# Stack transfers of queries and keys in steps of their own, and a new order for every engine's steps

## The edit

Three things. `restack`, which brings the stacks of queries and of keys of one group of heads in one step of SyncE's list, gets two steps, one for each, with slots of their own (all engines yield twice so that the lists stay aligned). The numbers of `PLANS` are new in nearly every row, with `restack_a` and `restack_b` four long in place of two; the "warm" rows stay. VectorE's layer norm waits for the normalised tile of the sequence before ahead of writing mean and variance anew. No instruction of the computation and no transfer is added or removed.

```diff
     None: {
-        "load": [-376.8],
+        "load": [-206.3],
-        "restack_a": [-163.8, -118.6],
+        "restack_a": [-400.7, -289.5, -159.6, -62.2],
-        "max_rows0": [-34.3, -29.3, -27, -20.2],
+        "max_rows0": [-33.6, -32.9, -28.8, -21.3],
-        "values_a": [-253.4, -132.8],
+        "values_a": [-335.8, -319.7],
-        "restack_b": [36.6, 153.8],
+        "restack_b": [-69, 127.6, 153.6, 154.7],
...
     0: {
-        "load": [-342.1],
+        "load": [-429.2],
-        "restack_a": [-209.5, -207.4],
+        "restack_a": [-360.8, -238.6, -182.7, -180],
...
     -1: {
-        "finish": [164.1, 172.3, 202.4, 220.2, 238.1, 264.7, 283.8, 303.7, 306.2, 321, 323.6, 340.1, 342.9, 375.7],
+        "finish": [206.1, 211.4, 283.1, 301.1, 309.8, 316.7, 323.9, 332.7, 346, 366, 372.2, 378.1, 400.3, 470.2],
-        "scores_b": [13.5, 13.8, 14.9, 15.6, 21.8, 28.9, 38.2, 46, 55.1, 57.7, 64.6, 71.6, 73.1, 80, 83.6, 85.4, 91.8, 98.2],
+        "scores_b": [17.1, 17.5, 18.7, 27.7, 28, 34.3, 36.4, 53.2, 83, 90.9, 101.5, 102.1, 114.8, 131.7, 133.2, 150.9, 152.5, 161.4],
...
             for k in range(GROUPS):
-                yield e.restack(b, k, "a"), [max(at("restack_a")[k], front[-1] + 1, end_a[2] + k)]
+                yield e.restack(b, k, "a"), [max(t, front[-1] + 1, end_a[2] + k) for t in at("restack_a")[2 * k:2 * k + 2]]
...
             for k in range(GROUPS):
-                yield e.restack(b, k, "b"), [max(at("restack_b")[k], back[-1] + 1, of_b - 2 * SLOTS + k)]
+                yield e.restack(b, k, "b"), [max(t, back[-1] + 1, of_b - 2 * SLOTS + k) for t in at("restack_b")[2 * k:2 * k + 2]]
...
                 last.then_inc(S["stats" + n], 1)
                 yield
+                q.wait_ge(S["xn" + n], b)
                 q.wait_ge(S["stats" + n], b + 1)
...
                         eng.dma_start(to[BLK * r:BLK * r + ROWS, GROUP * g:GROUP * g + GROUP, :],
                                       src[:, r, GROUP * g:GROUP * g + GROUP, :]).then_inc(S[f"stacked_{n}{a}{g}"], 16)
-                yield
+                    yield
```

More of the change, by code:

```diff
@@ L38 @@
         "warm": [0, 0, 0, 0, 0, 0, 0, 0, 0, 0, 0, 0, 0, 0, 0, 0, 0, 0, 0, 0, 0, 0],
-        "load": [-376.8],
-        "prepare_front": [-140.7, -140.6, -125.1, -106.6, -97.9, -97.9, -95.8, -91.5, -88.2, -87.9, -84.2, -81.2],
-        "restack_a": [-163.8, -118.6],
-        "row_maxima0": [-65.1, -62.3, -60.7, -59.4, -56, -54.6, -45.9, -41.6, -37],
-        "max_rows0": [-34.3, -29.3, -27, -20.2],
-        "row_maxima1": [-30.9, -27.2, -23.8, -18.8, -17.2, -16.4, -14.1, -10.2, -6.9],
-        "max_rows1": [-6.5, -5.5, -2.6, -1.4],
@@ L46 @@
-        "values_a": [-253.4, -132.8],
-        "middle_front": [36.2, 36.4, 37.3, 41.4, 44.7, 49.9, 53.8, 55, 58.1, 63.6, 65.7, 70.4],
-        "restack_b": [36.6, 153.8],
-        "middle_back": [76.5, 78.2, 80.7, 84.4, 88.3, 88.8, 90.3, 91.2, 93.3, 96, 97.5, 100.4, 101.1, 101.2, 104.5, 105.4, 106.4, 108.8, 109.9, 110.2, 111, 113.4, 113.7, 115.9, 119.2],
-        "values_b": [-442.3, -243.3],
-        "finish": [31.9, 33.5, 36.6, 41.3, 47, 47.6, 50.4, 53.3, 57.9, 58.4, 65.3, 82.7, 86.2, 130.9],
@@ L52 @@
[L52 to L55, removed]
+        "load": [-206.3],
+        "prepare_front": [-143.9, -138.9, -121.3, -106, -99.3, -97.3, -94.3, -89.7, -88.3, -86.8, -84, -82.5],
@@ new lines @@
+        "restack_a": [-400.7, -289.5, -159.6, -62.2],
+        "row_maxima0": [-65, -63.2, -60, -57.8, -57.4, -54.6, -45.4, -40.8, -36.9],
+        "max_rows0": [-33.6, -32.9, -28.8, -21.3],
+        "row_maxima1": [-31.8, -27.9, -23.5, -19.4, -19, -17.1, -14.4, -10.4, -6.7],
+        "max_rows1": [-4.5, -4.4, -3.7, -0.1],
+        "values_a": [-335.8, -319.7],
+        "middle_front": [37.8, 38.5, 39.4, 41.4, 45.9, 49.5, 52.9, 54, 57.9, 63.5, 66.3, 70.6],
+        "restack_b": [-69, 127.6, 153.6, 154.7],
@@ new lines @@
+        "middle_back": [74.4, 74.4, 79.9, 85.4, 86.7, 86.8, 89.7, 90.9, 97.8, 98, 99.2, 101.9, 102.1, 103.2, 104.5, 105.5, 105.8, 109.9, 111.2, 111.8, 112.1, 112.3, 113.5, 114, 115.7],
+        "values_b": [-409.9, -165.5],
+        "finish": [32.7, 33.7, 34.8, 42.1, 46.2, 48.5, 50.6, 52.6, 53, 59.1, 66, 83.4, 85.7, 151.8],
+        "scores_a": [-7, -6.6, -0.1, 0.1, 1.7, 3.9, 7, 7.5, 8.7, 10.7, 11.9, 12.2, 14.4, 17.4, 18, 20.6, 20.9, 21.4],
+        "weigh_a": [-0.1, 6.4, 6.6, 7.6, 8.3, 11.5, 11.8, 13.9, 16.9, 19.9, 20.5, 22.8, 23.4, 25.9, 26.2, 29.3],
@@ L56 @@
+        "scores_b": [-10.3, -8.9, -5.3, -3.6, -3, 0.2, 2.9, 4.2, 6.7, 8.4, 12.4, 12.8, 13.9, 15.9, 18.9, 21.3, 23, 24.2],
+        "weigh_b": [-3.6, 2.4, 2.5, 5.1, 6.6, 8.5, 10, 11.4, 14.6, 19.8, 21.2, 23.7, 23.8, 25.7, 27.1, 30.1],
     },
@@ L58 @@
         "warm": [0, 0, 0, 0, 1, 0, 1, 0, 1, 0, 0, 0, 0, 0, 3, 1, 1, 5, 1, 0, 0, 1],
-        "load": [-342.1],
-        "prepare_front": [-333.9, -330.3, -329.1, -308.8, -299.7, -297.3, -277.9, -262.9, -257.8, -249.9, -245.9, -235.9],
-        "restack_a": [-209.5, -207.4],
-        "row_maxima0": [-229.2, -207.6, -207.4, -197.6, -174.7, -173.5, -149.5, -147.9, -147.1],
-        "max_rows0": [-120.2, -90.9, -69.8, -69.7],
-        "row_maxima1": [-120, -63.7, -62.8, -54.2, -54.1, -47.5, -45.3, -44.5, -44.3],
@@ new lines @@
+        "prepare_front": [-393.1, -387.3, -344.2, -343.4, -336, -329.7, -300.8, -297.6, -282.2, -276.8, -275.7, -273.2],
+        "restack_a": [-360.8, -238.6, -182.7, -180],
+        "row_maxima0": [-259.3, -240.9, -225.1, -220, -175.8, -167.4, -163.6, -161.1, -142.4],
+        "max_rows0": [-108, -99.7, -68.9, -66.9],
+        "row_maxima1": [-75.6, -62.4, -57.7, -56.3, -55.5, -53.6, -50.2, -48.3, -45.6],
+        "max_rows1": [-39.7, -39.5, -31.4, -21.7],
+        "values_a": [-178.6, -80.1],
@@ new lines @@
+        "middle_front": [30.8, 32.7, 37, 40.3, 42, 47, 47, 47.3, 47.8, 49.5, 50.3, 50.5],
+        "restack_b": [-77.3, -53.7, -49.3, 11.8],
+        "middle_back": [53.3, 54.9, 55.6, 57.7, 60.2, 60.9, 61.4, 61.8, 66.5, 67.6, 68.5, 69.7, 70, 71.3, 71.8, 71.9, 72.5, 74, 74.8, 76.2, 77.1, 79.1, 80.2, 82.1, 85.7],
+        "values_b": [-308.2, -58.3],
+        "finish": [35.2, 39.1, 41.4, 51.8, 53.9, 54.9, 62.6, 63.1, 67.4, 71.9, 83.8, 85.9, 86.1, 87.5],
+        "scores_a": [-60.5, -58, -56.4, -51.9, -46.7, -40.1, -35.4, -23.6, -14.7, -10.6, -7.8, 0.1, 3.4, 10, 11.8, 14.6, 16.9, 19.7],
@@ L76 @@
+        "weigh_a": [-48.5, -42.8, -37.2, -24.7, -19.3, -16.9, -16, -10.5, 8.7, 9.8, 14.3, 18, 18.6, 21.8, 25.6, 28.6],
+        "scores_b": [-10.7, -8.2, -4.6, -1.8, 1.3, 6.8, 9.4, 9.4, 11.1, 11.9, 17, 18.4, 18.9, 21.5, 22.1, 25.2, 26.1, 28.3],
+        "weigh_b": [-2.4, 1.2, 4.4, 9.6, 9.9, 13.4, 17.1, 17.7, 20.7, 23, 24.3, 26.3, 26.6, 28.6, 30.5, 31.4],
     },
@@ L78 @@
         "warm": [0, 0, 0, 6, 0, 0, 0, 5, 0, 0, 0, 0, 2, 0, 0, 1, 1, 0, 6, 6, 0, 0],
[L79 to L95, removed]
+        "load": [-108.1],
+        "prepare_front": [-530.7, -498.9, -490.6, -481.3, -479.6, -470.6, -435.6, -426.1, -362.9, -333.9, -326.8, -322.5],
@@ new lines @@
+        "restack_a": [-324, -224.7, -169.7, -148.4],
+        "row_maxima0": [-64.9, -64.3, -59.3, -58.6, -58, -57.1, -57, -55.9, -55.3],
+        "max_rows0": [-48, -47, -45.4, -44.6],
+        "row_maxima1": [-45, -39.4, -36, -35.9, -32.4, -27.8, -26.8, -25.7, -23.7],
+        "max_rows1": [-22.3, -22.2, -4.1, 4.7],
+        "values_a": [-59.4, -33.6],
+        "middle_front": [37.8, 38, 38.1, 41.1, 41.4, 43.3, 46.2, 47.3, 48.9, 50.6, 51.5, 53.2],
+        "restack_b": [-89, -53.8, -36.4, -26.7],
@@ new lines @@
+        "middle_back": [57.5, 57.9, 59, 63.9, 72, 72.9, 74.2, 77.2, 83.2, 83.6, 85.2, 87, 88.3, 88.8, 89.1, 94.1, 99.2, 104.9, 105.1, 106.3, 107.2, 108.2, 109.5, 111.1, 117.6],
+        "values_b": [-152.6, -64.1],
+        "finish": [34.2, 34.6, 35.9, 40.9, 46.5, 53.7, 58.1, 65.4, 81.1, 84.1, 86.4, 94.6, 94.8, 130.8],
+        "scores_a": [-12.4, -3.4, -0.6, 3.3, 4.2, 7, 7.2, 7.2, 10.7, 12.9, 14.2, 15.8, 17.5, 18, 20.4, 20.7, 23.6, 27.2],
+        "weigh_a": [3.3, 5.9, 7.4, 8.4, 8.9, 11.9, 12.9, 15.4, 17, 19.9, 20.1, 24.9, 26.1, 26.2, 29.7, 34.2],
@@ L96 @@
+        "scores_b": [-12.4, -12.2, -9, -5.3, -1.1, -0.4, 1.3, 1.6, 6.2, 11.2, 12.4, 15.9, 16.3, 18.5, 20.4, 23, 23.6, 24.8],
+        "weigh_b": [-1.5, 0, 1.1, 3.9, 7.6, 9.7, 12.8, 13.8, 17, 22.4, 22.6, 23.7, 23.9, 28.7, 32.6, 32.8],
     },
@@ L98 @@
         "warm": [0, 0, 0, 0, 0, 0, 0, 0, 4, 2, 0, 0, 1, 0, 0, 0, 0, 6, 0, 0, 0, 2],
[L99 to L112, removed]
@@ L113 @@
-        "weigh_a": [1.3, 5.5, 5.6, 7.5, 8.7, 9.3, 11.4, 11.7, 13.7, 14.8, 16.1, 18.6, 19.2, 23.4, 26.8, 26.9],
-        "scores_b": [-11.3, -10, -8.2, -4.5, -3.6, -2, 2.8, 4.7, 5.6, 10.1, 10.5, 11.2, 12.9, 15.2, 18.2, 21.3, 24, 25.7],
-        "weigh_b": [-3.3, 3, 3.7, 6.6, 7.5, 8.6, 10.3, 12.7, 17.2, 17.6, 21.1, 25.6, 26.2, 26.3, 28, 28.2],
+        "load": [-143.3],
+        "prepare_front": [-204.1, -179, -148.1, -130.4, -127.9, -125.6, -120.4, -119.9, -118.3, -111.1, -101.1, -98.2],
```

(69 more changed lines are left out.)

## The program it belongs to

```python
x = x + attn_a(layernorm(x))   # q_lat = einsum(q, k_eff); softmax(causal(q_lat @ c_kv / sqrt(8))) @ c_kv, then v_eff
x = x + ffn(layernorm(x))      # sigmoid(xr @ W_r) * (square(relu(xk @ W_k)) @ W_v), xr and xk mix x with x one token back
x = x + attn_b(layernorm(x))   # q, k l2-normalised per head, softmax(causal(8 * q @ k)) @ v, then Wo
x = x + ffn(layernorm(x))
```

## Baseline

| what | value |
|---|---|
| runs, median (lowest to highest) | 1004.73 us (1002.25 to 1009.97) |
| profiled execution: time, and its span | 1004.1 us, 1002.3 us |
| granted TensorE clock, mean | 0.962 |
| TensorE matmul busy | 916.5 us, 91% |
| VectorE busy | 818.2 us, 82% |
| ScalarE busy | 756.7 us, 75% |
| GpSimd busy | 277.2 us, 28% |
| mean busy share of the 16 DMA engines for the main queue | 46.1% |
| chain that ended last | PE 66%, DVE 10%, DMA 9%, ACT 5%, SPq 5%, issue 4% |

### Profiler output for the unedited kernel

One profiled execution on the slowest core, in us unless ns is written; L12 is line 12 of the kernel. 1 busy time (PEld: TensorE's weight loads), 2 busy tenths in 40 slices (PEclk: granted clock), 3 DMA queues, 4 the chain that ended last, 5 costly groups with the idle time before them and its releaser, 6 DMA issues.

```text
span 1002.3 us, 45715 instructions
## 1 busy us (share of the span) xinstructions
PE 916.5 (91%) x20179; PEld 524.5 (52%) x20179; DVE 818.2 (82%) x2053; ACT 756.7 (75%) x978; POOL 277.2 (28%) x261
## 2 busy tenths in 40 slices
PE   3678999999899998999899998989999999999996
PEld 1434455555456554555555554555555455555544
DVE  3888987989788997888898897979899899965634
ACT  2135787888777887788798887879797878898882
POOL 6110332314133141423223141322323131314211
PEclk8679999999899999999999999999999999999999
DMA  5364182657237262554828165381726582234240
GB/s 138 65 144 98 59 187 49 138 157 192 52 104 171 65 170 52 164 118 120 160 66 186 32 188 93 116 165 66 181 54 177 122 188 47 82 62 114 60 107 23
DMA packets 118967, 113.49 MB, mean 113 GB/s; under 512 B 15216, under 2 KB 110576, under 8 KB 118768
## 3 DMA queue, kind: packets, MB, share of 16 engines
q1 hardware_dynamic: 118768, 110.56, 46.1%
HBM read 55.22 MB, written 54.53 MB: 109 GB/s over the span
## 4 chain that ended last, share of the span: by engine, by line
PE 66%; DVE 10%; DMA 9%; ACT 5%; SPq 5%; issue 4%; POOL 1%; POOLq 0%; DVEq 0%; ACTq 0%
PE acc L785 21%; PE pool L767 13%; PE pool L629 12%; PE pool L691 5%; DVE rowmax L1132 5%; DMA stack_qa<-mturned 4%; PE pool L707 3%; PE pool L645 3%; PE pool L740 3%; ACT prob L981 3%; DMA scratch_qb<-parts_q 2%; SPq L1554 2%; PE pool L624 2%; SPq L1575 2%; PE pool L800 1%
## 5 line engine op out<-in xcount | busy, mean ns | idle before, releaser
L981 ACT ACTIVATE prob<-pool 128x1024 f32<-128x1024 f32 x576 | 564.5, 1029 | 118.9 <-PE pool L707 108.9
L1132 DVE TENSOR_REDUCE rowmax<-pool 128x2 f32<-128x1024 f32 (+7 forms) x480 | 359.6, 791 | 79.6 <-PE pool L707 77.7
L785 PE MATMUL acc<-prob,vals_a 128*32 128x512 f32 (+7 forms) x2048 | 169.6, 430 | 2.5 <-issue 1.9
L785 PE MATMUL acc<-prob,vals_b 128*32 128x512 f32 (+7 forms) x2048 | 161.8, 413 | 0.4 <-DVE turned_b L1171 0.4
L691 PE MATMUL pool<-stack_ka,stack_qa 48*64 48x512 bf16 (+7 forms) x2048 | 118.4, 302 | 27.5 <-issue 15.9
L767 PE MATMUL pool<-stack_qa,stack_ka 51*64 51x512 bf16 (+7 forms) x2048 | 115.8, 299 | 20.0 <-DMA stack_qa<-mturned 16.4
L707 PE MATMUL pool<-mask_t,ident_b 64*64 64x128 bf16 (+1 forms) x2304 | 130.4, 214 | 1.9 <-issue 1.9
L1376 POOL TENSOR_TENSOR rstd<-mv,minus_half 128x4 f32<-128x4 f32 x64 | 65.1, 1017 | 238.7 <-DVE mv L1086 238.4
L767 PE MATMUL pool<-stack_qb,stack_kb 48*64 48x512 bf16 (+7 forms) x2048 | 110.6, 292 | 7.3 <-ACT prob L981 2.5
L785 PEld LDWEIGHTS acc<-prob,vals_a 128*32 128x32 f32 x2048 | 54.8, 111 | 61.9 <-issue 45.5
L767 PEld LDWEIGHTS pool<-stack_qa,stack_ka 51*64 51x64 bf16 x2048 | 43.6, 107 | 81.6 <-issue 49.1
(11 more groups left out here) (135 smaller groups left out, 1354.7 us busy)
## 6 DMA issues: line engine op xcount, KB each, us to landing
stack_qa<-scratch_qa SPq DMA_DIRECT2D x64, 192.0 KB, 4.6
stack_ka<-scratch_ka SPq DMA_DIRECT2D x64, 192.0 KB, 5.1
stack_kb<-scratch_kb SPq DMA_DIRECT2D x64, 192.0 KB, 3.9
stack_qb<-scratch_qb SPq DMA_DIRECT2D x64, 192.0 KB, 4.7
scratch_qa<-parts_q SPq DMA_DIRECT2D x16, 384.0 KB, 2.6
scratch_ka<-parts_k SPq DMA_DIRECT2D x16, 384.0 KB, 3.1
scratch_qb<-parts_q SPq DMA_DIRECT2D x16, 384.0 KB, 2.5
scratch_kb<-parts_k SPq DMA_DIRECT2D x16, 384.0 KB, 3.2
```

The lines of the kernel that those rows point to most:

```text
L785: last = eng.matmul(acc[32 * j:32 * j + 32, BLK * blk:T], vals[a][:, blk, GROUP * g + j, :], prob[n % NPROB][:, k, at:at + T - BLK * blk], ...
L981: eng.activation(prob[n % NPROB][:, :, :], place["unit", n][0][:, :, :], ACT.Exp, scale=scale).then_inc(S["exped"], 1)
L1132: last = eng.tensor_reduce(to, of, axis=AX.X, op=ALU.max)
```

## Measured

The kernel now needs 2.9% less time.

The kernel after took 971.18 us (median of 4 runs, 969.66 to 972.69), beside 1003.49 us for the kernel before on the same chip (4 runs, 999.41 to 1009.97). The ratio is 0.9709, with a 95% interval of 0.9668 to 0.975; ratios here are taken over fast runs alone (the chip has a second, slower state) and are not the quotient of the two medians. It is faster by some 32 us by the medians, some 29 by the ratio. The profiled execution has a span of 968.1 us, 34.2 less than before.

The account below looks back on a forecast made before the run. TensorE was taken to bound the filled kernel, with only its idle time movable: half of 16.4 us plus a quarter of 15.9, about 12, less some 2 lost, took 1004.7 to 995 us, between 981 and 1012.

Parts of the forecast that it names:

- TensorE is the bound in the steady part: Once filled, TensorE bounds the kernel: matmuls under way 97.36 us in the hundred from 800, 91.87 from 600.
- so its busy time stays: On TensorE: no matmul, exponential or transfer added or removed, so 916.5 us busy stays and only some 86 us idle can move.
- the sum: TensorE's idle time: half of 16.4 us and a quarter of 15.9 removed, about 12, less some 2 lost elsewhere.
- The reason that was given: SyncE's in-order list: stack steps wait for scratch (25.4 us) or an older stack's reads (11.2 us), holding row maxima behind them.
- nearly as they are: The start, bound by VectorE's row maxima and the loads, and the end, a single sequence's chain, hardly change.
- The rival: New order fits worse: 100 to 900 us runs at 91.87 per hundred, 20 us lost, about 1025; slower by over 1%: 0.18.

## Review

### Why the prediction was right in its direction and wrong in its size

The main cause of the measured gain is one move in SyncE's list. The row maxima of one of the two groups of heads are small transfers that TensorE waits for, and the stacks of the second group, for the next sequence, no longer all stand ahead of the second group's row maxima of the sequence at hand. In the kernel after it is the keys' stack that goes behind. Moving that one step, with separate steps for queries and keys but all other slots old, took 973.88 us beside 1001.62 before. Moving queries and keys of that group together, one number in the old table and nothing else, took 972.73. Putting queries and keys into one early step again, with every other new slot kept, took 993.88. The change as a whole took 971.18 beside 1003.49, where the prediction had 995.

- That TensorE is the bound in the steady part, and that its waiting could be moved, held: idle time fell from 85.8 to 67.1 us with the same 20179 matmuls. The step "so its busy time stays" failed, and it is the larger miss: busy time fell by 15.5 us (916.5 to 901.0), for which the sum had nothing.
- That the row maxima wait for what stands ahead of them in SyncE's list held. The reason that was given is not what changed: that a stack step stands there until scratch is written (25.4 us) or an older stack is read (11.2 us). These waits were 22.3 and 13.7 us after the change, and the one for scratch still stands ahead of the row maxima. In nine of the ten sequences from 3 to 12 of the kernel before it was over before ScalarE had written the second group's maxima, and in the tenth it ended 0.1 us behind; the waits for an older stack came to less than 5 us around all ten places together.
- What stands ahead costs twice, in issue and in landing. Before, in sequences 3 to 12, the first transfer of the second group's maxima was issued 2.8 us on average after ScalarE had written them, and 2.0 us after the change; with the whole group moved behind it, 0.7 us. And where the wait for them is on the chain of waits, the last transfer took 2.6 to 6.6 us from issue to release before, and 2.5 to 2.6 us in the two places left after. They are 6 KB each, behind stack transfers of 192 KB each. The Trainium skill, on the page "DMA: Bandwidth & Descriptors", in the section "Two DMAs through the same engine are not ordered", says that within one queue of one DMA engine descriptors start in order, though pipelined; the trace agrees as far as it goes, in that the small transfers landed late (6.6 us at the worst) with four pairs of big ones issued just ahead. How much of the late landing is order and how much is load on the DMA engines is not shown.
- The sum failed as well. "I take half of the 16.4 and a quarter of the 15.9 as removed, about 12 us", less 2 for losses, left 10 us of idle time, and 18.7 went. Of TensorE's wait for the row maxima, 16.4 us, nearly all went (0.9 left), and of its 15.9 us of issue nearly nothing (15.6 left), 8.8 of it being one wait in the first 50 us. Halving a wait whose cause the change takes away had no reason in the rows.
- What the sum lacked is the clock. A row of 91.87 us of matmuls per hundred stood beside a granted clock of 0.97, and the prediction read only the first number. At the end of a wait of 3.4 us for row maxima the clock was 0.50 over the 5 us from 260 us, which is the lower of its two levels, 1.2 GHz. The Trainium skill, on the page "TensorE: Matmul & The Clock Gate", in the section "HAM oscillation — how this bites in real kernels", describes such a swing between half and full clock in a kernel that waits for transfers; the trace agrees, with the 0.50 right behind the wait. In the eight stretches of 100 us from 100 to 900 us the clock fell short of 1.00 by 14 hundredths in all before and by none after, 14 us of full-speed time. Over whole spans (an estimate: the span times what its mean granted clock lacks of 1) this loss fell by some 19 us with the whole change, by 12 and 10 in the two kernels that moved the one step in the old table (keys alone, then queries and keys), and by 4 with the steps joined again; busy time fell by 15.5, 9.8, 8.4 and 3.8 us. The two go together in all four.
- The price of the clock by itself stays open. With spare matmuls in the waits the clock stayed at 1.00 from 100 to 900 us and the kernel took 997.06 us beside 1001.11, a ratio whose interval (0.992 to 1.0011) shows no clear change. TensorE's busy time without the spare work was 12.5 us less, but the spare work took 16.1 us.
- Start and end were left "nearly as they are", and that held: the first row maxima leave at 40.0 us in both, and the stretch behind the last is 113.0 and 113.4 us.
- The rival, a new order that fits the chip worse than the old, at 1025 us, did not come about. With the steps joined again the new slots took 0.9945 of the time of before (0.9902 to 0.9988), so without the separate steps they are worth about half a per cent. The rival's average of 94.4 us of matmuls per hundred is 94.9 in the trace, which would have made its loss 24 us in place of 20.

### What to carry to other kernels

Look at what stands ahead of a small transfer that the busiest engine waits for: here 24 KB of row maxima stood behind stacks of 192 KB each, and moving one step of the list behind them made the kernel 2.6% faster (a ratio of 0.9736). When a wait is to be priced, take it as gone in full where the change removes its cause, and read the granted clock of the stretches behind it as well as the idle time. A re-ordering of everything is best taken apart by changing one number in the old order: the gain may be in that number alone.

### What the runs showed of the hardware

Waits of TensorE for row maxima of 3.4 us at the most, nine in all, went with granted clocks of 0.97 to 0.98 over six stretches of 100 us, and 0.50 over the 5 us in which the longest ended. With one step of SyncE's list moved, these waits fell to 2.0 us in all and the clock was 1.00 in seven of eight such stretches. Keeping TensorE at work through the waits with six spare matmuls each time also brought 1.00, but that work took 16.1 us, about as long as the waits had been, and the kernel showed no clear gain (1001.11 to 997.06 us). Work put in to hold the clock has to be priced against the waits that it fills.
